# Tokenizer front of an audio tower: VectorE 32x32 transposes and row-tiled adjacency matmuls in place of TensorE transposes and full-height matmuls

### What is the reference?

```python
xg = x.reshape(b, p, s2, f).transpose(0, 1, 3, 2)        # 4096 tokens (b, p), 207 nodes, 16 positions
h = gelu(einsum('nm,bpmd->bpnd', adj, xg) @ w1, approximate=False)
g = einsum('nm,bpnd->bpmd', adj, h) @ w2                 # node sums of adj only; folded into wp here
out = g.reshape(b, p, f * s2) @ wp
```

### What does the change do?

The front works through 32 tiles of 128 tokens. VectorE turns each tile in 32x32 blocks from `x_in` into `raw`: nodes within a chunk of 32 on partitions, and the four token groups of a tile in the four row groups of 32 partitions. Six chunks of 32 nodes and one of 16 make up the 208 (that last one lies doubled, high and low part being summed in one pass). ScalarE rounds `raw` to the high part, VectorE subtracts for the low part, both now from SBUF. Adjacency matmuls are 32 rows high, one row group for each of four PSUM banks, against an adjacency that is replicated four times over the partitions. ScalarE does all copies out of PSUM. One fold goes with each pair of tiles; wfold is stored once, whole, and the main stage splits it in its first block. x, wp and all that the main stage loads are begun by the sync engine; y and wfold stores by GpSimd. y lies in DRAM by tiles of 128 tokens, so that `y_turned` is read in rows of 128 elements. Setup of the replicated adjacency on VectorE and TensorE is left out below.

```diff
+RT = 32
+NQ = P // RT
+NB = 7
+LAST = NB - 1
+LAST_M = LAST * RT
+NODE_GROUPS = ((0, 2), (2, 4), (4, NB))
+NG = len(NODE_GROUPS)
...
+                def load_x(t, u):
+                    sp.dma_start(x_in[:, u, 0:ROW], x_rows[bass.ds(t * P, P), :]).then_inc(x_loaded[u], 16)
+                def load_x_next(t, u):
+                    sp.wait_ge(x_turned, NG * (t - 2) + NG)
+                    load_x(t, u)
+                def load_wp(f):
+                    for c, m0 in enumerate(M_START):
+                        sp.dma_start(wp_in[:, c], wp_rows[m0:m0 + P, bass.ds(f, 1), :].squeeze(1)
+                                       ).then_inc(wp_loaded, 16)
...
-                    sp.dma_start(y_turned[:, lo:hi], y_rows[b, :, lo:hi]).then_inc(y_loaded[n], 16)
+                    for s in range(SUBS):
+                        sp.dma_start(y_turned[:, lo:hi, s], y_rows[b, :, lo:hi, s]).then_inc(y_loaded[n], 16)
...
+                load_x(0, 0)
+                sp.wait_ge(cleared, 2)
                 for j, (n0, nn) in enumerate(((0, P), (P, NODES - P))):
-                    sp.dma_start(adj_rows[0:nn, j, :], adj[n0:n0 + nn, :]).then_inc(adj_loaded, 16)
-                sp.wait_ge(fold_cleared, 1)
+                    sp.dma_start(adj_rows[0:nn, j, 0:NODES], adj[n0:n0 + nn, :]).then_inc(adj_loaded, 16)
                 for c, m0 in enumerate(M_START):
                     sp.dma_start(adj_fold[:, c, 0:NODES], adj[m0:m0 + P, :]).then_inc(fold_adj_loaded, 16)
-                with sp.Fori(0, FOLD_BLOCKS) as b:
-                    for half in range(2):
-                        store_y_quarter(b, 2 * half)
-                        store_y_quarter(b, 2 * half + 1)
-                        store_fold(b, half)
-                with sp.Fori(FOLD_BLOCKS, BLOCKS - 1) as b:
-                    for n in range(HALF):
-                        store_y_quarter(b, n)
-                for s in range(2):
-                    sp.wait_ge(y_stored[s], 64)
+                load_wp(0)
+                load_x(1, 1)
+                with sp.Fori(1, PAIRS) as pair:
+                    load_x_next(2 * pair, 0)
+                    sp.wait_ge(fold_done, 2 * pair)
+                    load_wp(pair)
+                    load_x_next(2 * pair + 1, 1)
...
+                sp.wait_ge(fold_stored, 32 * PATCH)
+                sp.wait_ge(x_low, NG * XTILES)
                 load_wfold(0)
-                for n in range(HALF):
-                    store_y_quarter(BLOCKS - 1, n)
-                for s in range(2):
-                    sp.wait_ge(y_stored[s], 64 * BLOCKS)
+                sp.wait_ge(x_used, NG * XTILES)
                 for n in range(1, len(LOADS)):
                     load_wfold(n)
...
+                def store_y(t, u, j):
+                    n0, nn = NODE_SPLIT[j]
+                    pool.wait_ge(y_copied[j], 2 * t + 2)
+                    pool.dma_start(y_dram[t, n0:n0 + nn], y_out[0:nn, u, j]).then_inc(y_stored[u][j], 16)
+                def store_fold(i):
+                    for j, (n0, nn) in enumerate(NODE_SPLIT):
+                        pool.wait_ge(fold_copied, 2 * i + j + 1)
+                        pool.dma_start(wfold_rows[n0:n0 + nn, bass.ds(i, 1), :].squeeze(1), wfold_out[0:nn, j]
+                                     ).then_inc(fold_stored, 16)
...
-                def turn(b, dg, first=False):
-                    if dg % HALF == 0:
-                        pe.wait_ge(x_loaded[dg // HALF], 32 * b + 32)
-                    for c in range(WINDOWS):
-                        if not (first and dg < 2):
-                            pe.wait_ge(x_low, WINDOWS * (GROUPS * b + dg - 2) + c + 1)
-                        for e in range(DG):
-                            for s in range(SUBS):
-                                last = nc.tensor.transpose(
-                                    ps_xT[:, dg % 2, c, e * TB + s * P:e * TB + (s + 1) * P],
-                                    x_in[:, dg // HALF, s, DG * (dg % HALF) + e, M_START[c]:M_START[c] + P], ident[:])
-                        last.then_inc(x_turned, 1)
...
+                def fill_group(t, u, j, g):
+                    n0, nn = NODE_SPLIT[j]
+                    lo, hi = NODE_GROUPS[g]
+                    if j == 0:
+                        pe.wait_ge(x_low, NG * t + g + 1)
+                    for c in range(lo, hi):
+                        products = PRODUCTS if c < LAST else ((PART_HIGH, PART_HIGH), (PART_LOW, PART_LOW))
+                        for n, (a, v) in enumerate(products):
+                            for q in range(NQ):
+                                rows = slice(RT * q, RT * q + RT)
+                                last = nc.tensor.matmul(ps_y[0:nn, j, q, :], adjT[rows, a, c, n0:n0 + nn],
+                                                        xs[rows, u, v, c, :], start=(c == 0 and n == 0),
+                                                        stop=(c == LAST and n == len(products) - 1))
+                    if j == 1:
+                        last.then_inc(x_used, 1)
+                    elif g == NG - 1:
+                        last.then_inc(first_done, 1)
+                def fold(i):
+                    pe.wait_ge(wp_loaded, 32 * i + 32)
                     for j, (n0, nn) in enumerate(NODE_SPLIT):
-                        if place is not None:
-                            bank_free(b, place[0], j, *place[1:])
-                        at = place[0] if place is not None else dg
-                        terms = [(c, a, v) for c in range(WINDOWS) for a, v in PRODUCTS]
-                        for n, (c, a, v) in enumerate(terms):
-                            last = nc.tensor.matmul(ps_adj[0:nn, at % 2, j, :], adjT[:, a, c, n0:n0 + nn],
-                                                    xT[:, dg % 2, v, c, :], start=(n == 0), stop=(n == len(terms) - 1))
-                        last.then_inc(adj_done, 1)
-                def fold(b, i, place):
-                    pe.wait_ge(wp_loaded[i], 32 * b + 32)
+                        for c in range(WINDOWS):
+                            last = nc.tensor.matmul(ps_y[0:nn, 0, j, :], adj_fold[:, c, n0:n0 + nn],
+                                                    wp_in[:, c, :], start=(c == 0), stop=(c == WINDOWS - 1))
+                        last.then_inc(fold_done, 1)
+                def front_tile(t, pair, u, first=False):
+                    if not first:
+                        pe.wait_ge(y_copied[0], 2 * t)
+                    if u == 1:
+                        pe.wait_ge(fold_copied, 2 * pair + 2)
+                    for g in range(NG):
+                        fill_group(t, u, 0, g)
+                    if not first:
+                        pe.wait_ge(y_copied[1], 2 * t)
+                    for g in range(NG):
+                        if u == 0 and g == NG - 1:
+                            pe.wait_ge(y_copied[0], 2 * t + 2)
+                            fold(pair)
+                        fill_group(t, u, 1, g)
...
+                def x_high_part(t, u, g, first=False):
+                    lo, hi = NODE_GROUPS[g]
+                    act.wait_ge(x_turned, NG * t + g + 1)
                     if not first:
-                        act.wait_ge(fold_stored[i], 64 * b)
+                        act.wait_ge(x_used, NG * (t - 2) + g + 1)
+                    nc.scalar.copy(xs[:, u, PART_HIGH, lo:hi, :], raw[:, lo:hi, :]).then_inc(x_high, 1)
+                def copy_y(t, pair, u, j, first=False):
+                    n0, nn = NODE_SPLIT[j]
+                    if not first:
+                        act.wait_ge(y_stored[u][j], 16 * pair)
+                    if j == 0:
+                        act.wait_ge(first_done, t + 1)
+                    else:
+                        act.wait_ge(x_used, NG * t + NG)
+                    to = y_out[0:nn, u, j].rearrange("p d (q t) -> p q d t", q=NQ)
+                    for half in range(2):
+                        qs = slice(2 * half, 2 * half + 2)
+                        nc.scalar.copy(to[:, qs], ps_y[0:nn, j, qs, :].rearrange("p q (d t) -> p q d t", t=RT)
+                                       ).then_inc(y_copied[j], 1)
...
+                def front_pair(pair, first=False, second=False, ahead=True):
+                    t = 2 * pair
+                    x_high_part(t + 1, 1, 0, first)
+                    if not first:
+                        copy_y(t - 1, pair - 1, 1, 1, first=second)
+                    x_high_part(t + 1, 1, 1, first)
+                    copy_y(t, pair, 0, 0, first)
+                    x_high_part(t + 1, 1, 2, first)
+                    copy_fold(pair, first)
+                    if ahead:
+                        x_high_part(t + 2, 0, 0)
+                    copy_y(t, pair, 0, 1, first)
+                    if ahead:
+                        x_high_part(t + 2, 0, 1)
+                    copy_y(t + 1, pair, 1, 0, first)
+                    if ahead:
+                        x_high_part(t + 2, 0, 2)
...
```

(158 more changed lines are left out.)

254 lines of the change are left out of this document (87 added, 167 removed).

### What did one profiled run look like?

The page is one execution under the profiler, slowest core; times in us unless marked ns, Lnnn a source line. Parts: engine busy times, 40 slices in busy tenths (PEclk is TensorE's granted clock), DMA queues, the critical chain, the costliest instruction groups (busy, mean ns, idle before and its releaser), DMA issues. The chain is left out here.

```text
span 2512.2 us, 36906 instructions
## 1 busy us (share of the span) xinstructions
PE 2357.2 (94%) x13286; PEld 1584.5 (63%) x13286; DVE 1113.9 (44%) x1916; ACT 1221.1 (49%) x1882; POOL 278.0 (11%) x279
## 2 busy tenths in 40 slices
PE   8999999989999999999999999598999774999998
PEld 6676777755555555555555555366666443888886
DVE  4555555532222222222222222367776743555553
ACT  3444444446665655566565665222222122666664
POOL 2111000000000000000000000201000001444442
PEclk9999999989999999999999999799999886999999
DMA  7777766684122111121122110400000033667664
GB/s 244 271 259 272 240 238 241 219 293 163 64 64 64 64 64 56 63 63 61 54 63 64 63 64 9 181 17 17 17 17 34 17 151 126 168 189 200 178 188 88
DMA packets 147329, 308.34 MB, mean 123 GB/s; under 512 B 10277, under 2 KB 64152, under 8 KB 147224
## 3 DMA queue, kind: packets, MB, share of 16 engines
q1 hardware_dynamic: 118296, 202.06, 24.1%
q0 software_dynamic: 28928, 104.72, 13.9%
HBM read 196.64 MB, written 110.10 MB: 122 GB/s over the span
## 5 line engine op out<-in xcount | busy, mean ns | idle before, releaser
L487 ACT ACTIVATE hidden<-ps_hid 128x1024 f32<-128x1024 f32 x416 | 403.7, 1022 | 381.2 <-PE ps_hid L376 381.2
L401 PE MATMUL ps_h<-wfold_b,g_sb 128*128 128x512 f32 x1920 | 484.6, 401 | 0.0
L401 PEld LDWEIGHTS ps_h<-wfold_b,g_sb 128*128 128x128 f32 x1920 | 347.9, 188 | 202.9 <-issue 133.3
L604 DVE TENSOR_TENSOR g_sb<-ps_g,g_sb 128x512 fp32r<-128x512 f32 x208 | 143.9, 692 | 712.9 <-ACT g_sb L495 712.9
L324 PE MATMUL ps_adj<-xT,adjT 128*128 128x512 f32 (+1 forms) x1536 | 389.9, 403 | 6.2 <-DVE xT L532 6.2
L324 PEld LDWEIGHTS ps_adj<-xT,adjT 128*128 128x128 f32 (+1 forms) x1536 | 250.3, 170 | 89.4 <-DVE xT L532 6.4
L386 PE MATMUL ps_g<-hidden,w2pair 128*32 128x512 f32 x1664 | 226.0, 616 | 0.0
L376 PE MATMUL ps_hid<-y_split,w1t 32*128 32x512 f32 x2496 | 202.6, 427 | 13.2 <-issue 9.3
L434 ACT CAST xT<-ps_xT 128x512 fp32r<-128x512 f32 x256 | 137.8, 590 | 143.4 <-PE ps_xT L298 143.4
L1543 PE MATMUL ps_hid<-pickedT,w_sb 128*128 128x512 f32 x768 | 191.6, 399 | 1.6 <-DVE pickedT L1652 1.6
L532 DVE TENSOR_TENSOR xT<-ps_xT,xT 128x512 fp32r<-128x512 f32 x256 | 164.9, 685 | 41.1 <-ACT xT L434 41.1
(11 more groups left out here) (145 smaller groups left out, 2429.5 us busy)
## 6 DMA issues: line engine op xcount, KB each, us to landing
x_in<-in_x POOLq DMA_DIRECT2D x64, 828.0 KB, 8.7
y_turned<-y_dram SPq DMA_DIRECT2D x48, 768.0 KB, 4.6
y_dram<-y_out SPq DMA_DIRECT2D x64, 512.0 KB, 3.4
w_in<-in_L_ffn_w SPq DMA_DIRECT2D x32, 1024.0 KB, 6.4
y_dram<-y_out SPq DMA_DIRECT2D x64, 320.0 KB, 4.2
y_turned<-y_dram SPq DMA_DIRECT2D x16, 1024.0 KB, 5.4
wp_in<-in_L_tok_wp POOLq DMA_DIRECT2D x32, 256.0 KB, 3.9
wfold_dram<-wfold_out SPq DMA_DIRECT2D x32, 256.0 KB, 3.9
```

The source lines that it names most:

```text
L401: last = nc.tensor.matmul(ps_h[:, s, :], g_sb[:, u, a, cols], wfold_at(v, 2 * n + c), start=(n == 0 and c == 0 and m == 0), stop=(n == STE ...
L487: nc.scalar.activation(hidden[:, i % 2, 2 * half:2 * half + 2, :], ps_hid[:, 2 * half:2 * half + 2, :], ACT.Gelu).then_inc(gelu_done, 1)
L604: nc.vector.tensor_tensor(g_sb[:, i % 2, PART_LOW, :], ps_g[:, i % 2, :], high(g_sb[:, i % 2, PART_HIGH, :]), ALU.subtract).then_inc(g_low, 1)
```

### How long did it take before?

| what | value |
|---|---|
| time, median of 3 | 2511.67 us (2510.98 to 2512.27) |
| the profiled execution's own time | 2513.7 us |
| its span | 2512.2 us |
| busy share of the span: PE / DVE / ACT / POOL | 94% / 44% / 49% / 11% |
| the page's slices of 62.8 us in which the front lies | 0 to 7, and most of 8 |
| data moved in the whole span | 308.34 MB, mean 123 GB/s |

### What happened to the run time?

New time over old: 0.942, so faster.

The kernel after takes 2366.35 us (2365.84 to 2367.16, four runs) against 2511.97 us before in the same comparison: a ratio of 0.942, 95% interval 0.9404 to 0.9436. Its profiled span is 2364.2 us, against 2512.2.

The account below looks back on a forecast made before the run. The prediction took TensorE to bound the front before, with TensorE and the tighter data as two near limits after, and TensorE the main stage. Sum: 2511.7 - 141 = 2371 us; it forecast 2372 us, range 2335 to 2430.

Parts of the forecast that it names:

- TensorE bounds the front, 522 us, and the transposes leave it: In the front: TensorE is busy throughout, 128 groups and 16 folds make 522 us, and the change takes transposes off it.
- A tile costs 10.5 us of TensorE, four row groups side by side: In the changed front: 8.6 to 12 us of matmuls plus 1.7 of half fold a tile, taken as 10.5.
- VectorE and ScalarE fit under it, 8.3 and 8 us a tile: In the front: VectorE's turning and subtracting takes an estimated 8.3 us a tile, ScalarE's rounding and copies about 8, under TensorE.
- The data become the tighter limit; 11.4 us a tile: In the changed front: data, at 9.4 to 11 us a tile, limit more tightly; with single buffers, 11.4 us a tile.
- 22 us before the first tile, 365 for the tiles, 20 to the first project: near 415: Start of the main stage: about 22 us, 32 tiles in 365, 20 to the first project; near 415 instead of 556.
- The main stage stays bound by TensorE: In the main stage: TensorE still bounds it; splitting wfold and reading y hide under it, for a few us at its start.
- y is read in rows of 512 bytes under TensorE's time: In the main stage: reading y in 512-byte rows hides under TensorE, for a few us at the stage's start.

### Why was the prediction right, and where some of its steps were not?

The main cause of the measured outcome: the front keeps TensorE busy nearly from end to end, and the change took work off it. (A fold is the multiplication of a slice of wp by the adjacency; the main stage is what reads the front's y back, and a step of it ends with the project, the matmul with wfold.) Per 256 tokens the front went from 32.65 to 23.86 us, 141 us in all of the 148 by which the profiled execution became shorter (the time went from 2511.97 to 2366.35 us). Start-to-start times give the terms: 128 groups (two positions of 256 tokens each) lost transposes of 0.79 us each (101 us); the adjacency went from 366 us (12 full-height matmuls a group in 2.86 us) to 300 us (5,120 row-tiled ones at 18.74 us per 320), which gave 66 us; folds cost 3 us more, and new gaps 24 us. With six of eight transposes left out of the kernel before, it took 2440.69 instead of 2510.67 us, which shows the first term on the chip. The second rests on the traces alone.

- "TensorE bounds the front, 522 us, and the transposes leave it": right. Leaving transposes out shortened the group from 3.65 to 3.02 us, with nothing behind it.
- "A tile costs 10.5 us of TensorE, four row groups side by side": right in kind, small by 0.7 us. In an unbroken run of 320 a row-tiled matmul of 512 columns took 58.6 ns, so a tile with its half fold takes 11.2 us. Four of them took the time of one full-height matmul (234 ns against 238), so what the adjacency gained came from the count: 80 such times per 256 tokens instead of 96, since chunks of 32 nodes fit 208 nodes where two windows of 128 overlap. The Trainium skill, "TensorE: Matmul & The Clock Gate", section Measured speedup vs the span model, has 3.07 times for four row tiles of 32 rows and 512 columns; this trace shows 4 x 238 / 234 = 4.06, and the measurement decides here.
- "VectorE and ScalarE fit under it, 8.3 and 8 us a tile": right that they fit. VectorE was busy 8.0 us of a tile's 11.93, and ScalarE 7.7. But the 8.3 does not come out of the rate that it was said to rest on: 2 x 3,584 elements at 512 in 0.68 us make 9.5. The larger instructions were cheaper for each element: a transpose of 1,024 took 1,237 ns and one of 512 took 670, 1.1 ns for each further element, where 0.68 us for 512 is 1.3. The Trainium skill, "Vector Engine (DVE) Microarchitecture Reference", section 3.8, has one element per cycle and lane for it; the rows show the slope, and none of them shows how long a cycle is.
- "The data become the tighter limit; 11.4 us a tile": this step missed, though the tile came to 11.93. What held the tile above TensorE's 11.2 was the order of the sync engine's queue: x has one buffer for even tiles and one for odd ones, and the load of the odd tile's x stood behind that of wp, whose buffer comes free only with the fold; so it began 5.9 us after its own buffer was free. With the two loads exchanged and nothing else, the kernel took 2338.68 us, TensorE had no gap in the front, and the same queues carried 346 GB/s instead of 321. The single buffers of raw and PSUM cost nothing there either. The data are a limit just below: with one of the three products left out as well, a tile took 10.3 us at some 376 GB/s, inside the 9.4 to 11 us that the prediction had; that rests on one run.
- "22 us before the first tile, 365 for the tiles, 20 to the first project: near 415": these terms add up to 407, so the 415 has 8 us without a source, and without them the forecast would have been 2363 us. Measured were 20.5, 381.8 and 17.7 us, which make 420. The 8 us hid half of the 17 by which the tiles were sized too small.
- "The main stage stays bound by TensorE", with a few us lost at its start: this step missed by 15 us. Before, TensorE stood idle 9.3 us at five turns of its loop and then ran slow steps behind four of them; the first y load of a block was filling the queues as the loop went back. The new cut of the y loads starts it one step later. With that start alone moved in the kernel before, it took 2496.85 instead of 2510.67 us; with the old cut put back into the kernel after, it took 2375.05 instead of 2366.35 us and the five gaps were back. What the load held up is most likely the fetch of TensorE's instructions: the gaps are seen only where the loop goes back, and the engine waits for no semaphore. In all ten stalled turns of two kernels (the one before, and the one after with the old cut) a packet of the instruction queue begins 3.5 to 4.4 us into the last step ahead of the turn, amid the load's packets or behind most of them, and TensorE starts again 2.57 to 2.64 us after it began. Where no load is under way at the turn (three turns each of the kernel after, and of the one before with the load moved), it begins 2.0 to 2.1 us into that step. The trace does not say for which engine a packet is. The Trainium skill, "Runtime: NRT & Kernel Launch", section Instruction fetch mechanics, fits: blocks of 16 KiB come by DMA, and a taken branch out of the loaded window waits for its fetch. The packets of the trace have 16,384 bytes.
- "y is read in rows of 512 bytes under TensorE's time": as foreseen, no cost is seen; the steps take 4.85 us as before.

So the total, 2366 against 2372 forecast, was near partly because misses cancelled: the first project came at 420 us instead of 415, the main stage was 15 us shorter, and the passage to attention 4.5 us longer. That last one was not tried and stays open. It belongs to the program and not to one execution: from the start of the last project matmul to the sync engine's first load of attention, 9.7 us pass in the profiles of all three kernels with the front before, and 15.5 to 15.6 in all four with the front after.

### What carries over to other kernels?

When an engine is busy throughout a stage, price a change by what leaves that engine, and then read the first new wait behind it: here it was not bandwidth but one load that stood in a queue behind another's wait. Put loads into an in-order queue by the time at which their buffers come free. And look at where large loads start against the turns of long loops: one step's shift was worth 14 us with no work changed. Where tiles are uneven, take the mean over many of them and not one.

### What did the runs show of the hardware that was not expected?

- Five turns of TensorE's loop cost 1.75 to 2.04 us of idle TensorE each while a load of 768 KB was under way (1.18 to 1.65 us in the kernel after with the old cut). Where the load started a step later, a turn cost 0.2 us at most, in steps of 4.85 to 5.12 us.
- In the kernel before, gaps of 1.80 to 2.04 us in a busy TensorE were each followed by a step of 6.4 us instead of 4.85, with the granted clock at half of full speed (1.2 GHz) for part of it; the gap of 1.75 us was not. With transposes left out, gaps of 1.74 to 1.87 us were followed by such a step and one of 1.59 us was not; nor was any in the run with gaps of up to 1.65 us.
- The 16 DMA engines carried 377 GB/s over 100 us with loads and stores mixed, at a busy share of 0.99; a share of 0.96 at 346 GB/s did not yet hold up TensorE. The Trainium skill, "DMA: Bandwidth & Descriptors", section Where 436 GB/s comes from, has about 358 GB/s per core for transfers between HBM and SBUF; this run, with one core at work, went above it.
